# Where early weight loads stand in the queue of gathers: a mixture-of-experts layer on eight cores

### What is the reference?

```python
def _expert(x, Wg, Wu, Wd):
    return jax.nn.silu(x @ Wg.T) * (x @ Wu.T) @ Wd.T
shared = _expert(x, Wg_s, Wu_s, Wd_s)
logits = jnp.einsum('bsh,eh->bse', x, Wr) + rb
probs = jax.nn.sigmoid(logits)
scores, idx = jax.lax.top_k(probs, TOP_K)
cw = (jax.nn.one_hot(idx, E_ROUTED, dtype=x.dtype) * scores[..., None]).sum(-2)
out = shared
for e in range(E_ROUTED):
    out = out + cw[..., e:e + 1] * _expert(x, Wg[e], Wu[e], Wd[e])
...
x = _layernorm(x + _L0_ffn_ref(x, ...), axis=-1)
```

### What was edited?

The early gathers for the next group move: they stood ahead of all pairs of the running block, and now stand between them. Next pair 0 goes behind the small block's pair 1, next pair 1 behind its pair 2, next pair 2 behind the second large block's pair 1. In the last group shared pairs 0 and 1 take those places. At the end, y rows 0, 1, 2 and shared pairs 4, 5 are issued in another order, and y rows 2 and 3 go to a buffer `yc` in the half of `xb` that is no longer needed, so that they wait for no shared pair to be used up.

```diff
+AHEAD = {(1, 1): [(2, 0)], (1, 2): [(2, 1)], (2, 1): [(1, 2)]}
...
-    yb = [sb(f"yb{q}", 4096, off=ring0 + 16384 * q) for q in range(4)]
+    yb = [sb(f"yb{q}", 4096, off=ring0 + 16384 * q) for q in range(2)]
+    yc = sb("yc", 4096, off=xb0)
...
-    YBUF = [0, 0, 1, 1, 0, 0, 2, 2, 3, 3, 4, 4, 0, 0, 1, 1]
+    YBUF = [0, 0, 5, 5, 1, 1, 0, 0, 5, 5, 2, 2, 1, 1, 0, 0]
...
-                if b % 3 == 1 and b + 2 < NBLK:
-                    gather_pair(b + 2, 0)
-                if b % 3 == 2 and b + 1 < NBLK:
-                    for s in range(1, NSP):
-                        gather_pair(b + 1, s)
                 for s in range(0 if b % 3 else NSP, NPAIR):
                     gather_pair(b, s)
-            for s in range(4):
+                    for nb, ns in AHEAD.get((b % 3, s), ()):
+                        if b + nb < NBLK:
+                            gather_pair(b + nb, ns)
+                        else:
+                            pair_free(gp, NBLK + 1, ns)
+                            shared_pair(ns)
+            for s in range(2, 4):
                 pair_free(gp, NBLK + 1, s)
                 shared_pair(s)
...
-                elif YBUF[f] > 0:
+                elif YBUF[f] in (1, 2):
                     gp.wait_ge(s_umm, G_OF[NBLK] + 8 * YBUF[f])
...
             gather_y(0)
+            pair_free(gp, NBLK + 1, 4)
+            shared_pair(4)
             gather_y(1)
-            for s in range(4, NPAIR):
-                pair_free(gp, NBLK + 1, s)
-                shared_pair(s)
             gather_y(2)
+            pair_free(gp, NBLK + 1, 5)
+            shared_pair(5)
             gather_y(3)
```

More of the change, by code:

```diff
@@ L138, in build_program @@
     xbv = xb[:].rearrange("p (h k t) -> p h k t", h=2, k=8)
+    xb0 = pos[0] - 4 * 8 * T // 2
     spare = sb("spare", 8192, BF16, off=pos[0] - 4 * 8 * T // 2)
@@ L205, in xgs @@
         return xgt[:, (b % 2) * 2048:(b % 2) * 2048 + 2048]
-    YBUF = [0, 0, 1, 1, 0, 0, 2, 2, 3, 3, 4, 4, 0, 0, 1, 1]
+    YBUF = [0, 0, 5, 5, 1, 1, 0, 0, 5, 5, 2, 2, 1, 1, 0, 0]
     def yslot(f, k):
-        buf = ya if YBUF[f] == 0 else yb[YBUF[f] - 1]
+        buf = {0: ya, 5: yc}.get(YBUF[f]) or yb[YBUF[f] - 1]
         return buf[:, (f % 2) * 2048 + k * 1024:(f % 2) * 2048 + (k + 1) * 1024]
@@ L247, in build_program @@
         s_xg = [sem(f"xg{q}") for q in range(4)]
-        s_yg = [sem(f"yg{q}") for q in range(10)]
+        s_yg = [sem(f"yg{q}") for q in range(12)]
         s_sinit = sem("state_init")
```

### Where does the old version spend its time?

The page is one execution under the profiler, slowest core; times in us unless marked ns, Lnnn a source line. Parts: engine busy times, 40 slices in busy tenths (PEclk is TensorE's granted clock), DMA queues, the critical chain, the costliest instruction groups (busy, mean ns, idle before and its releaser), DMA issues.

```text
span 1858.8 us, 34862 instructions; the slowest of 8 cores (1833.4 to 1858.8 us)
## 1 busy us (share of the span) xinstructions
PE 1672.8 (90%) x13024; PEld 1066.1 (57%) x13024; DVE 665.6 (36%) x1322; ACT 420.0 (23%) x907; POOL 246.2 (13%) x273
## 2 busy tenths in 40 slices
PE   5998998989799998898897998989979989996896
PEld 2444554545444446776675766767757667752342
DVE  2445777767635211211111111212111212213766
ACT  2233444535321111111111111112111111111100
POOL 2000000000000112112022022121220221112222
PEclk9999999989999999899999999999999989999898
DMA  9945111212395648569299297593993965699875
GB/s 159 182 71 92 58 58 58 76 40 84 70 198 93 113 117 168 103 128 178 53 165 183 50 181 138 104 185 71 172 172 56 190 133 108 122 208 231 268 228 172
DMA packets 61538, 243.33 MB, mean 131 GB/s; under 512 B 17536, under 2 KB 21760, under 8 KB 54976
## 3 DMA queue, kind: packets, MB, share of 16 engines
q0 software_dynamic: 41360, 169.67, 53.0%
q1 hardware_dynamic: 20016, 71.43, 10.8%
HBM read 713.41 MB, written 47.71 MB: 409 GB/s over the span
## 4 chain that ended last, share of the span: by engine, by line
PE 60%; DMA 26%; DVE 6%; issue 5%; ACT 1%; POOL 1%; another core or an unknown queue 1%; DVEq 0%; ACTq 0%; POOLq 0%; SPq 0%
PE PS L728 31%; PE PS L739 11%; DMA spare<-WALL,idxw 10%; DMA ring<-WALL,idxw 9%; PE PS L497 9%; PE PS L616 3%; DMA yb<-YS,idxy 2%; DMA wv<-WV 2%; PE PS L598 1%; DMA OUT<-xf 1%; PE PS L591 1%; DVE bst L1144 1%; PE PS L765 0%; DVE sst L1203 0%
## 5 line engine op out<-in xcount | busy, mean ns | idle before, releaser
L728 PE MATMUL PS<-xgt,ring 128*128 128x256 bf16 (+1 forms) x3776 | 373.6, 263 | 47.7 <-DMA ring<-WALL,idxw 30.9
L1255 DVE TENSOR_TENSOR hbuf<-sg,PS 128x256 bf16<-128x256 bf16 (+2 forms) x432 | 183.4, 426 | 613.3 <-PE PS L728 555.8
L739 PE MATMUL PS<-ring,hbuf 128*128 128x512 bf16 x1760 | 386.4, 380 | 4.5 <-DVE xf L1464 2.2
L728 PEld LDWEIGHTS PS<-xgt,ring 128*128 128x128 bf16 x3776 | 331.5, 101 | 88.0 <-issue 54.4
L956 ACT ACTIVATE sg<-PS 128x256 bf16<-128x256 f32 (+2 forms) x432 | 166.3, 388 | 697.9 <-PE PS L728 559.6
L739 PEld LDWEIGHTS PS<-ring,hbuf 128*128 128x128 bf16 x1760 | 172.1, 98 | 209.2 <-issue 8.5
L728 PE MATMUL PS<-xgt,spare 128*128 128x256 bf16 (+1 forms) x2112 | 216.8, 267 | 38.3 <-DMA spare<-WALL,idxw 32.3
L728 PE MATMUL PS<-xb,ring 128*128 128x512 bf16 x1024 | 224.9, 382 | 24.4 <-DVE hbuf L1255 23.2
L728 PEld LDWEIGHTS PS<-xgt,spare 128*128 128x128 bf16 x2112 | 190.7, 102 | 64.3 <-issue 42.7
L424 POOL DMA_INDIRECT ring<-WALL,idxw x105 | 104.1, 992 | 779.9 <-PE PS L728 378.6
L728 PEld LDWEIGHTS PS<-xb,ring 128*128 128x128 bf16 x1024 | 100.5, 99 | 147.5 <-issue 29.9
(11 more groups left out here) (212 smaller groups left out, 1196.1 us busy)
## 6 DMA issues: line engine op xcount, KB each, us to landing
ring<-WSH POOLq DMA_DIRECT2D x12, 2048.0 KB
YS<-xf SPq DMA_DIRECT2D x39, 512.0 KB
xf<-XR SPq DMA_DIRECT2D x16, 512.0 KB, 3.6
X1F<-xf SPq DMA_DIRECT2D x16, 512.0 KB, 2.7
xf<-X1F SPq DMA_DIRECT2D x16, 512.0 KB
OUT<-xf SPq DMA_DIRECT2D x16, 512.0 KB
xp<-XPW POOLq DMA_DIRECT2D x4, 1024.0 KB, 43.9
xb<-XW POOLq DMA_DIRECT2D x4, 1024.0 KB, 88.6
```

Of the source, the lines that this page charges most:

```text
L728: mm = te.matmul(bank(2 * up + c % 2, 0, n), pair_buf(seq, q)[:, up * 4096 + k * 512 + ii * 128:up * 4096 + k * 512 + (ii + 1) * 128], rhs ...
L739: mm = te.matmul(bank(4 + 2 * (c % 2) + oh), hbuf[:, ki * hst + c * 128:ki * hst + c * 128 + 128], ring[s][:, w0:w0 + 512], start=(ki == 0 ...
L1255: ve.tensor_tensor(hout, sg[:, (m % 2) * 512:(m % 2) * 512 + n], bank(2 + m % 2, 0, n), ALU.mult).then_inc(s_h, 1)
```

### What were the times without the change?

| quantity | value |
|---|---|
| median of 3 runs (lowest, highest) | 1860.42 us (1857.04, 1863.4) |
| the profiled execution's own time | 1860.36 us |
| span of its slowest core, core 7 | 1858.8 us |
| spans of the eight cores | 1833.4 to 1858.8 us |
| granted TensorE clock, mean of a core | 0.959 to 0.964 |
| TensorE matmul busy | 1672.8 us (90%) |
| GpSimd's DMA queue, share of 16 engines | 53.0% |
| y rows into `yb`, issue to landing, shortest / median / longest | 4.3 / 7.5 / 44.6 us |

### What was expected?

The prediction took TensorE to bound the blocks, with 63 us in 13 waits for weight gathers. From 1860.4 us it took 20 us for seven groups and 22 us for the tail, giving 1818 us, range 1802 to 1841.

### Did it help?

Faster: a run takes 2.9% less time than it did.

| | before | after |
|---|---|---|
| median (lowest, highest) of 4 runs each | 1859.74 us (1857.04, 1863.4) | 1806.77 us (1803.1, 1809.03) |
| ratio, 95% interval | | 0.9712 (0.9687 to 0.9737) |
| span of the profiled execution, core 7 the slowest in both | 1858.8 us | 1801.6 us |

The change saves 53 us, 2.9%. The median forecast was 1818 us; the measured time lies in the forecast range. Ratios leave out disturbed executions, in which the cores of one die run longer at a lower granted clock, while the medians given count all; where that leaves few executions, the interval is wide.

The account below looks back on a forecast made before the run.

Parts of the forecast that it names:

- The mechanism in a group: Routed blocks: small block's pair 0 lands 15 us sooner, pair 3 waits some 9 us, second large block's 4.47 us wait goes.
- a group gains about 3 us of its 10, seven groups about 20: Routed blocks: waits and low clock saved, less 1 to 3 us lost behind the new wait; about 20 us in all.
- the whole 22 us: Tail: TensorE's wait for VectorE's hbuf, behind a y gather that shared pairs 4 and 5 delay, goes; 22 us.
- The strongest: Groups where an expert changes: real gathers of pairs 2 and 3 come 15 and 30 us later; 1870 us; slower had 0.06.
- The milder rival: Small block's pair 3: the new wait costs as much as both old ones, only the tail gains; 1838 us; no own chance.

Follow-up runs that it names:

- shared pairs 0 and 1 late: The changed kernel with shared pairs 0 and 1 put back behind all routed gathers; 1817.87 us, ratio 0.971 (0.965 to 0.976).
- y rows as before: The changed kernel with y rows, their buffers and shared pairs 4 and 5 put back, shared pairs 0 and 1 still early; 1803.71 us, ratio 0.968.

### Why was the prediction right in its direction and short in its size?

**The main cause.** About two thirds of the gain are in the routed blocks (37.9 us on the slowest core of the two profiles): gathers that move nothing, but that TensorE waits for, had loads for the next group right ahead of them in the queue, and these loads now stand where most of their time passes before TensorE comes to the gather behind them. The other third is in the tail, the stage from the shared expert's first matmul to the end (19.5 us), where the rows of expert results (y rows) no longer stand behind as many loads of shared weights. With the reordering of the routed gathers alone the kernel took 1815.0 us, 0.970 (0.966 to 0.974) of the kernel before, and in its trace the blocks took 904 us as the median of the cores, where they took 949 before; all kernels with the reordering have 904 to 912. With the y rows' part of the change alone it took 1851.15 us, 0.987 (0.982 to 0.992), and its blocks took 946 us. That the place in the queue is what counts, and not the amount of loading, is shown by one more move: with next pair 1 taken from ahead of the small block's pair 3 and the same loads in all, the waits for loads fell from a median of 29 to 38 us a core to 5.8. On the four cores with no other trouble the blocks then took 842 to 863 us, against 891 to 913 us on the four such cores of the changed kernel, run again. The other four cores had short stops for ScalarE and VectorE instead, and their blocks only went from 890 to 919 us to 875 to 899 us.

The total times divide the gain less well than the stages do. 0.970 for the routed gathers alone is no more than the 0.971 of the whole change in its first comparison, whose second gave 0.965 (0.954 to 0.976) on another chip. The two parts alone took 58 and 22 us less than the kernel before beside them, which is more than the 53 us of the whole.

**The mechanism in a group was right.** The forecast said that the small block's pair 0 would arrive 15 us sooner, that a new wait of about 9 us would open at its pair 3, that nothing would be gained up to there, and that the second large block would then start with no wait. The trace shows a new wait of 7.01 us in the group that was looked at and 47.8 us in seven groups, pair 3 landing 65.2 us after the group's start (TensorE came to it after 63.5 before), and 15.88 us for the second large block's first matmuls in every group. Each load ahead of an empty gather delays it by about 15 us, as the forecast had read from the two waits of before: 30.6 us lie between two empty gathers' landings, with two loads in between. The Trainium skill, page "DMA: Bandwidth & Descriptors", section "Queues, rings and completion order", says that a semaphore increment is a strongly ordered write, which lands only after every earlier write from the same DMA engine. The empty gathers landing only with the loads ahead of them agree with that.

**The step that failed in the blocks: "a group gains about 3 us of its 10, seven groups about 20".** Seven groups gained 38 us, 5.4 us each (872.8 us before, 834.8 after). The forecast's sum for a group was a gain of 5.94 us at the second large block (4.47 us of wait, 1.47 us of low clock), less 1 to 3 us of low clock behind the new wait; "about 3" takes the loss at its upper end. Measured, the small block's down matmuls start only 1.3 us later than before, as the mean of seven groups, and what comes behind them is 6.8 us shorter. The loss was small because the low clock behind the new wait only takes the place of that behind the old first one: the seven small blocks' gate and up matmuls are busy for 121.9 us before and 121.7 after. The gain was larger than in the single group that was read, above all by its low clock. In all seven the second wait was 30.3 us together, from 1.16 to 7.46 us, and the 144 matmuls behind it took 15.88 to 18.75 us, 13.4 us over seven times 15.88 in all, where seven times 1.47 are 10.3. Part of the gain was not seen at all: short stops of TensorE for ScalarE's `sg` tiles came to 12.5 us before and 2.8 us after on that core, while other short stops grew by less (those in which TensorE waited for nothing that the profile shows, from 5.6 to 7.9 us).

**The tail: the size was near, its reason was in good part wrong.** The forecast gave the whole 22 us to a wait for y row 2 behind shared pairs 4 and 5; the stage gained 19.5 us on the slowest core, since 5.3 us of wait stayed. But it made the new place of the y rows the cause and named the early shared pairs only in passing. With the new place of the y rows alone the traced tail took 203.5 us (204.5 before, medians of the cores), because y row 1 became the late one. That trace is of an execution of 1870.11 us where the median was 1851.15, and why that median lies 22 us under the kernel before is not shown. In the kernel with the reordered gathers, early shared pairs brought the tail from 203.6 to 192.1 us, and the new place of the y rows from there to 186.9; in the other order the y rows brought it to 197.7 and the early shared pairs from there to 186.9 (189.2 in the first trace of the changed kernel). So of 14 to 17 us, 8 to 12 belong to the early shared pairs and 3 to 6 to the y rows; the traces are of different comparisons and chips. That the forecast of the tail came within 3 us was therefore in part luck. A backlog in the queue at the start of the tail fits this: before, a y row took up to 44.6 us from issue to landing, and 4.3 us at the least. Loads done before the tail starts would help every y row, a new order inside it only some; this is argued from the traces, and no run isolates it.

**The rivals did not occur.** The strongest was that real gathers would come late in groups where the expert changes, 1870 us. It had no occasion: on every core the queue moved 6,144 packets of 16,384 bytes, which at 128 for a weight pair makes 48 pairs, six for each of the eight groups, and in the trace of before each of core 7's groups 2 to 7 has 768. So no expert changes inside a group with this data, and the runs say nothing on what such a change would cost. All seven groups of the slowest core became shorter, by 3.2 to 8.6 us. The milder rival, that the new wait would cost as much as both old ones (1838 us), fell on the same core: 63.2 us of waits for gathers became 51.5.

### What carries over to other kernels?

In an in-order DMA queue an empty or tiny transfer costs what is ahead of it. Put a prefetch behind the last transfer that the running block needs before the prefetch would end, and check each later one too: here the wait moved from pair 0 to pair 3 and was gone when the prefetch moved once more. Count a wait on TensorE as its idle time plus the low-clock time of the matmuls behind it (here 17.8 us of 38), and average over all repetitions of a stage before multiplying one of them. When transfers are late behind a backlog, first ask what can be loaded before the backlog forms: reordering inside it only makes another one late.

### What was not expected of the hardware?

In four of the traces (routed gathers alone, shared pairs 0 and 1 late, y rows as before, and the second of the changed kernel) one die has most of the waits for loads and the other most of the short stops; with next pair 1 later, few waits for loads are left and the stops are on one die. In the three others it is mixed. In the changed kernel's second trace, TensorE's waits from 700 to 1600 us on core 3 are

```profile
PE PS L733 <- DVE hbuf L1260: 24.9, 17, 3.3
PE PS L733 <- ACT sg L961: 24.0, 15, 2.8
PE PS L733 <- issue: 5.4, 6, 2.2
```

with no wait for a load at all, and on core 4 of the other die

```profile
PE PS L733 <- DMA ring<-WALL,idxw: 56.8, 10, 9.0
PE PS L733 <- DMA spare<-WALL,idxw: 4.3, 3, 2.4
```

Yet the blocks take 918.6 and 911.6 us. The stop that was looked at falls where GpSimd issues gathers back to back (core 3, all engines):

```profile
976.71 3.29 PE L733 MATMUL PS<-xgt,ring 128*128 128x128 bf16 x56
...
977.65 0.99 POOL L427 DMA_INDIRECT ring<-WALL,idxw  x1 [12.72 <-PE PS L744]
...
978.91 0.99 POOL L427 DMA_INDIRECT ring<-WALL,idxw  x1 [0.27 <-issue]
980.17 0.96 POOL L418 DMA_INDIRECT xg<-XG,idxx  x1 [0.27 <-issue]
981.18 0.29 DVE L1260 TENSOR_TENSOR hbuf<-sg,PS 128x128 bf16<-128x128 bf16 x1 [2.95 <-PE PS L733]
981.40 0.96 POOL L418 DMA_INDIRECT xg<-XG,idxx  x1 [0.27 <-issue]
...
981.61 0.61 PE L733 MATMUL PS<-xgt,ring 128*128 128x128 bf16 x8 [1.61 <-DVE hbuf L1260]
984.59 0.46 ACT L961 ACTIVATE sg<-PS 128x128 bf16<-128x128 f32 x2 [5.95 <-remote]
```

ScalarE stands still for 5.95 us until behind the burst, though TensorE's run of 56 matmuls ended at 980.0 (976.71 + 3.29). On core 4 the same burst of four issues (972.42 to 977.2) passes with 128 matmuls in one unbroken run. In the kernel with the later pair these stops are what is left, 28 to 38 us a core on cores 4 to 7 and 2 to 5 us on cores 0 to 3, and they go with the fact that its slowest core gained only some 15 us. Which die has them goes with the comparison here, and not with the kernel: in the three such kernels that ran side by side on one chip it is cores 4 to 7, in the two that ran on another chip cores 0 to 3. So it can belong to the chip or to the occasion; no kernel ran on both. What stops ScalarE and VectorE in a burst, and why mostly on one die, stays open; no run isolates it.
